# The row search over 1024 columns at a time, with adjacency rows fetched in 512 KB pieces

**Trace summary.** How to read it: one execution, slowest core, us unless ns; L and a number is a source line. 1 busy time by engine, 2 the same in 40 slices (tenths; PEclk the granted TensorE clock), 3 DMA queues, 4 the chain that set the end, 5 groups by cost and what they waited for, 6 DMA issues and landing times.

```text
span 1725.3 us, 25036 instructions
## 1 busy us (share of the span) xinstructions
PE 1632.9 (95%) x7817; PEld 741.9 (43%) x7817; DVE 1189.5 (69%) x2509; ACT 425.0 (25%) x942; POOL 182.2 (11%) x197
## 2 busy tenths in 40 slices
PE   6899999999999999999999999999999999999932
PEld 3334444444444444444444444444444444444410
DVE  4988597766777777777777777777777777777422
ACT  2233322222222222222222222222222222222200
POOL 1333300000000000000000000000000000000161
PEclk9999999999999999999999999999999999999966
DMA  6455445555555555555555555555555555553569
GB/s 231 104 134 165 128 136 132 121 117 122 122 125 126 121 124 120 122 123 127 122 122 127 128 128 128 128 128 128 128 122 123 123 126 127 120 122 81 141 181 191
DMA packets 412032, 225.11 MB, mean 130 GB/s; under 512 B 345696, under 2 KB 345696, under 8 KB 411872
## 3 DMA queue, kind: packets, MB, share of 16 engines
q1 hardware_dynamic: 405216, 207.96, 50.4%
q0 software_dynamic: 6784, 16.78, 4.4%
HBM read 107.22 MB, written 33.56 MB: 82 GB/s over the span
## 4 chain that ended last, share of the span: by engine, by line
PE 85%; DVE 7%; issue 3%; POOL 2%; DMA 1%; ACT 0%; SPq 0%; POOLq 0%; DVEq 0%; ACTq 0%
PE bank L1005 84%; POOL ht L522 1%; DVE rows L697 1%; DVE h1t L709 1%; DVE ht L994 1%; DVE stats L686 1%; DVE rows L702 1%; DMA h1t<-h1s 1%; DVE ci L869 0%; DVE cm L866 0%; DVE rows L871 0%; POOL rstd L480 0%; PE bank L1018 0%; DVE wijf L759 0%; PE bank L1155 0%
## 5 line engine op out<-in xcount | busy, mean ns | idle before, releaser
L1005 PE MATMUL bank<-v,work 128*128 128x512 f16 x3072 | 693.9, 379 | 4.6 <-DMA work<-gmat 3.7
L1005 PE MATMUL bank<-ht,tb 128*128 128x512 f16 x3072 | 693.3, 379 | 0.0
L1005 PEld LDWEIGHTS bank<-v,work 128*128 128x128 f16 x3072 | 300.1, 98 | 367.6 <-DMA work<-gmat 5.9
L1005 PEld LDWEIGHTS bank<-ht,tb 128*128 128x128 f16 x3072 | 298.1, 98 | 355.6
L871 DVE SCALAR_TENSOR_TENSOR rows<-bank,r_all,rows 128x512 f32<-128x512 f32 x256 | 189.1, 739 | 205.7 <-PE bank L1005 205.7
L608 ACT ACTIVATE rows<-rows,shift 128x512 f32<-128x512 f32 x256 | 181.5, 709 | 415.7 <-DVE shift L879 415.7
L874 DVE TENSOR_REDUCE bmax<-rows 128x1 f32<-128x512 f32 x256 | 175.6, 686 | 8.9
L827 DVE SCALAR_TENSOR_TENSOR gmat<-rows,gmat 128x512 f16<-128x512 f32 x256 | 175.6, 686 | 5.8 <-ACT gmat L624 5.8
L866 DVE MAX8 cm<-rows 128x8 f32<-128x512 f32 x256 | 175.9, 687 | 0.2 <-DVE r_all L822 0.2
L869 DVE FIND_INDEX8 ci<-cm,rows 128x8 uint32<-128x512 f32 x256 | 175.2, 684 | 0.0
L624 ACT ACTIVATE gmat<-rows 128x512 f16<-128x512 f32 x256 | 154.8, 616 | 12.2 <-DMA work<-gmat 9.1
(11 more groups left out here) (96 smaller groups left out, 695.7 us busy)
## 6 DMA issues: line engine op xcount, KB each, us to landing
rows<-in_adj_dram SPq DMA_DIRECT2D x256, 256.0 KB, 3.1
rows<-in_x_dram SPq DMA_DIRECT2D x8, 1024.0 KB, 6.1
tt_scratch<-rows SPq DMA_DIRECT2D x8, 1024.0 KB, 5.0
tb<-tt_scratch SPq DMA_DIRECT2D x32, 256.0 KB, 2.7
xt<-in_x_dram SPq DMA_DIRECT2D x32, 256.0 KB, 3.0
out_dram<-x SPq DMA_DIRECT2D x32, 256.0 KB, 3.3
out_dram<-ht POOLq DMA_DIRECT2D x8, 1024.0 KB, 19.5
wh_scratch<-whs SPq DMA_DIRECT2D x31, 256.0 KB, 3.3
```

Of the source, the lines that this page charges most:

```text
L1005: ins = nc.tensor.matmul(dst, a, b, start=first and n == 0 and m == 0, stop=last and n == len(cs) - 1 and m == 2)
```

**Starting point.**

| | before |
|---|---|
| time, median of 3 runs | 1729.71 us |
| the profiled execution: span | 1725.3 us |
| TensorE matmul busy | 1632.9 us (95%) |
| VectorE busy | 1189.5 us (69%) |
| ScalarE busy | 425.0 us (25%) |
| share of TensorE in the chain that ended last | 85% |
| share of VectorE in it | 7% |
| TensorE busy from 700 to 745 us | 45.00 of 45.00 us |
| VectorE busy from 700 to 745 us | 32.13 us |

**Computes.**

```python
# layer 0
h = jnp.maximum(_layernorm(x), 0.0)
a = (h @ Wq + bq) @ (h @ Wk + bk).T * scale        # 4096 x 4096
a = a + adj + adj                                  # adjacency, twice
x = x + softmax(a) @ (h @ Wv + bv)
# layer 1
h = jnp.maximum(_layernorm(x), 0.0)
wh = (h @ weight).reshape(n, 8, 64)
e = leaky_relu(awh_i[:, None, :] + awh_j[None, :, :], 0.2)
e = e + ((1.0 - adj) * -1e10)[:, :, None]
x = x + einsum('ijh,jhf->ihf', softmax(e, axis=1), wh)
```

**Modification.** The search runs once for two blocks, over 1024 columns, in the even blocks. Results go to four groups of eight instead of eight. After max_index there is now a wait before the scores are added. Adjacency pieces are 1024 columns (512 KB) and are issued in the odd blocks. The blocks of the scores, the softmax and the products stay at 512 columns.

```diff
+AW = 2 * BW
+NA = N // AW
...
-        adj_in = [[sem(f"adj{p}{g}_in") for g in range(NB)] for p in range(2)]
+        adj_in = [[sem(f"adj{p}{g}_in") for g in range(NA)] for p in range(2)]
...
             def load_row(t):
-                for g in range(NB):
-                    sp.dma_start(rows[:, t, g * BW:(g + 1) * BW], adj_rows[t][:, g * BW:(g + 1) * BW])\
+                for g in range(NA):
+                    sp.dma_start(rows[:, t, g * AW:(g + 1) * AW], adj_rows[t][:, g * AW:(g + 1) * AW])\
                         .then_inc(adj_in[t][g], 16)
...
-                    if ta is not None and load_adj:
-
-                        sp.dma_start(rows[:, ta.par, g * BW:(g + 1) * BW],
-                                     adj_rows[ta.t + 2][:, g * BW:(g + 1) * BW]).then_inc(adj_in[ta.par][g], 16)
+                    if ta is not None and load_adj and g % 2 == 1:
+
+                        sp.dma_start(rows[:, ta.par, (g - 1) * BW:(g + 1) * BW],
+                                     adj_rows[ta.t + 2][:, (g - 1) * BW:(g + 1) * BW]).then_inc(adj_in[ta.par][g // 2], 16)
...
-                        dve.wait_ge(adj_in[tq.par][g], 16 * (tq.n + 1))
-                        alone()
-                        link(nc.vector.max(cm[:, g], s))
-                        settle()
-                        alone()
-                        nc.vector.max_index(ci[:, g], cm[:, g], s)
+                        if g % 2 == 0:
+                            wide = rows[:, tq.par, g * BW:g * BW + AW]
+                            dve.wait_ge(adj_in[tq.par][g // 2], 16 * (tq.n + 1))
+                            alone()
+                            link(nc.vector.max(cm[:, g // 2], wide))
+                            settle()
+                            alone()
+                            link(nc.vector.max_index(ci[:, g // 2], cm[:, g // 2], wide))
+                            settle()
```

More of the change, by code:

```diff
@@ L110, in build @@
         r_all = sb("r_all", [P, NT], f32)
[L111 to L115, removed]
+        cm = sb("cm", [P, NA, 8], f32)
+        ci = sb("ci", [P, NA, 8], u32)
+        block_base = sb("block_base", [P, NA], f32)
+        cidx = sb("cidx", [P, NA], f32)
+        ceq = sb("ceq", [P, NA], f32)
         top = sb("top", [P, 8], f32)
@@ L464, in _ @@
             pool.memset(mhalf[:, :], -0.5)
-            pool.iota(block_base[:, :], pattern=[[BW, NB]], base=0, channel_multiplier=0,
+            pool.iota(block_base[:, :], pattern=[[AW, NA]], base=0, channel_multiplier=0,
                       allow_small_or_imprecise_dtypes=True)
@@ L909, in step @@
                     link(nc.vector.tensor_copy(idx_all[:, ds(tq.t, 1)], idxf_all[:, ds(tq.t, 1)]))
-            per_step = 4 + 2 * NB + 1 + 8
+            per_step = 4 + NB + 2 * NA + 1 + 8
             dve.wait_ge(wh_zero, 16)
```

**Effect.** Change in run time: +3.9%.

The kernel got slower: 1796.97 us (median of 4 runs, 1790.24 to 1804.82) against 1729.55 us before (median of 4 runs). The ratio is 1.039, with a 95% interval from 1.0365 to 1.0417. The profiled execution had a span of 1790.2 us, 64.9 us more than before.

What follows compares the result with a forecast made beforehand. TensorE bounds the main phase; h1t landing 1.4 to 1.9 us later, less 0.6 of slack, stalls it about 1.0 us in 30 steps: +30 us, with under 1 us back in the first step. Forecast 1758 us, 8 in 10 between 1738 and 1773.

Steps and rivals of the forecast that it cites:

- The main cause: Main phase, layer 1 product: h1t landing 1.4 to 1.9 us later would make TensorE, otherwise without gaps, stall each step.
- the size of the stall: TensorE before layer 1's product: lateness of 1.4 to 1.9 us less 0.6, about 1.0 us in each of 30 steps.
- VectorE's lateness: VectorE ahead of the fourth p_low: two searches over 1024 columns instead of three over 512, near +0.9 us.
- The passes themselves: VectorE's searches: 512 more columns in two passes +1.05 us, one pair of fixed costs less -0.4 us.
- The new wait behind max_index and the overlap lost with it: VectorE's searches ahead of the fourth p_low: new waits and lost overlap add about 0.3 us.
- The queue: Transfer queue, 512 KB piece right before h1t: 0.5 to 1 us of its extra time reaches h1t.
- The extra time of the piece: Adjacency transfer of 512 KB instead of 256 KB: +1.0 us, at 3.9 us per MB.
- the clock: TensorE's clock behind its waits: the prediction named no such cost and counted only the stall.
- The slack of 0.6 us: Between h1t's landing and the start of layer 1's product: about 0.6 us to spare in the kernel before.
- Fewer search instructions: VectorE in the main phase: worth nothing in themselves, since VectorE works in TensorE's shadow.
- The first step's gain: First step, bound by VectorE: gives back under 1 us, four pairs at about 0.2 us.
- The way to the other side: Transfer overtakes the larger piece, wide passes overlap better, slack holds: 1729 us; within 0.2% given 0.14, faster 0.06.

**Why the prediction was wrong.**

**The main cause, which was forecast.** In the main phase TensorE worked without a gap, and only one input came with little to spare: h1t, the transposed input of layer 1's product, 0.6 us ahead of its use in each step. The change made it land 2.6 us later, and the product then came 2.0 us later in each of 29 steps, of which the trace shows 1.8 us as TensorE's wait for h1t. With both parts of the change kept and h1t's transfer merely issued ahead of the 512 KB piece and not behind it, the kernel took 1728.2 us against 1729.2 before and 1797.0 with the change. TensorE's waits for h1t fell back from 67.9 to 14.8 us. That shows that the late h1t, with the lower clock behind its waits, is the whole cause.

**The step that failed: the size of the stall, forecast at about 1.0 us a step, 30 us in all.** It was h1t's lateness less the 0.6 us of slack, and the lateness was made of two terms, both too small.

- VectorE's lateness was put at +0.9 us: two searches over 1024 columns instead of three over 512, ahead of the instruction that makes the low half of the fourth probability block, behind which h1t's transfer is issued. It is +1.2 us (5.69 against 4.53 us). The passes themselves were priced right: 0.65 us forecast, 0.67 us measured (1.04 ns a column, forecast 1.02). The new wait behind max_index and the overlap lost with it were put at 0.3 us and are the other 0.5 us.
- The queue was put at 0.5 to 1 us: the part of the extra time of the larger adjacency piece, which is issued right ahead of h1t's transfer, that reaches h1t. It is 1.4 us. The extra time of the piece was forecast at 1.0 us and is 1.3 us (3.1 to 4.4 us), and it was wrong to let only a part of it reach h1t: behind a piece that is issued 0.6 us ahead, h1t lands 1.1 us after it at 256 KB and 1.2 us after it at 512 KB. With no piece right ahead h1t lands in 3.1 us, behind 256 KB in 3.6, behind 512 KB in 4.9 to 5.0.

Together 2.6 us less 0.6 of slack is 2.0 us. The steps did grow from 44.37 to 46.59 us on average; without the 6.8 us that the lower clock cost in them, that is 2.0 us a step, 58 us in 29 steps (30 steps were counted in the forecast). The slack of 0.6 us was right.

**A term that was put at nothing: the clock.** The prediction priced only the wait. In the profiled run TensorE's granted clock fell behind four of 28 such waits (0.72 over the first 6 us), and the next 120 matmuls took 25.5 us for 23.8. With a fifth case in the last tiles this is 8.5 us in all. Slower runs of the same kernel had a lower mean clock still (0.975 and 0.972 for 0.978), so the median of 1797 lies above the profiled run's 1792.

**What was right.** Fewer search instructions gained nothing in the main phase: VectorE was 29 us less busy, and with the stall repaired the time is that of before within the interval. Both parts matter: with the 512 KB pieces alone the kernel took 1754.3 us, with the wide search alone 1743.0 us. The first step's gain was real and small: TensorE waits 0.99 us ahead of its first weighted sum, for 2.14 us before, 1.15 us less; forecast was under 1 us. The way to the other side, in which the slack holds, did not come; with the two issues in the other order it does hold.

**What to carry to other kernels.**

When one engine is busy without a gap, list what feeds it and how far ahead of its use each input lands; here a change elsewhere was free until it ate the smallest of these margins, and then cost its excess in every step. Two delays on one input add up after the margin has been spent once, so their joint price is above the sum of the prices measured one at a time (67 us against 39 us here). Where an urgent transfer stands right behind a larger one on the same queue, count all that the larger one gains in length as lateness of the urgent one, and issue the urgent one first.

**What the runs showed of the hardware that was not expected.**

- The same small transpose took 3.1, 3.6 or 5.0 us from issue to landing by what was issued 0.6 us ahead of it on its queue: no large piece, 256 KB, or 512 KB.
- A wait of about 2 us was enough, in 4 of 28 cases, for TensorE's clock to be lowered behind it, at 1.7 us each. The four are the longest of the 28 (2.08 to 2.31 us), but it is not a matter of length alone: after a wait of 2.14 us ahead of the first weighted sum the clock stayed at full in the kernel before and fell in the one with the 512 KB pieces alone, which also had a wait of 2.46 us with the clock at full behind it. What else makes the difference was not tried.
